# A third array for the expert sums: scatter-adds over three DRAM arrays, and their reading back one array after the other

## The chip, the cores and the metric

The kernel is one program on one core of a Trainium2 chip. Its time is device time in microseconds (us) of one execution. Five engines work side by side and meet at semaphores: TensorE (PE; its weight loads are PEld), VectorE (DVE), ScalarE (ACT), GpSimd (POOL), and SyncE (SP), which only issues DMAs here. DMAs that SP issues stand in the profile's hardware queue, those that POOL issues (the indirect ones: gathers and scatters by a list of row numbers) in its software queue.

## The reference, cut to what matters

A decoder layer on 4 x 512 tokens of 512 floats, in three stages, each with a residual and a layer norm. The third stage is where most of the change lies: every token goes to 8 of 64 experts, and its row of the result is the sum of those experts' outputs.

```
x = layernorm(x + attention_like_recurrence(x))        # stage 1, per block of 512 tokens
x = layernorm(x + one_of_4_experts(x, token_id))       # stage 2, tokens sorted by expert
w, sel = top_k(softmax(x @ gate_w.T), 8); w = w / sum(w)
for e in 64 experts (at most 128 tokens each):         # stage 3
    h = silu(x[tokens of e] @ wg[e]) * (x[tokens of e] @ wu[e])
    y[tokens of e] += w[token, e] * (h @ wd[e])
x = layernorm(x + y)
```

## The kernel before

**Stage 1** runs over the four blocks of 512 tokens. It ends, block by block, with a layer norm whose rows POOL scatters into the DRAM array `xs_d`, sorted by the expert of stage 2 (`recurrence`, the scatter is line 1458, four of 128 rows for a block). While the last block is normed, DVE also splits the weights of stage 2 into a high and a low part for PE (`low`, line 889, 128 x 2048 floats). The last of these, `low(1, ...)` at line 999, stands in DVE's queue behind a wait for the last of POOL's scale factors (`rstE_made`).

**Stage 2** runs over 19 tiles of 128 sorted rows. SP reads the first ones (lines 469 and 475) once all scatters of stage 1 have landed. Each tile's normed rows are scattered to `x2_d` for the experts, and to `y_d[0]`, which thereby holds the residual of stage 3.

**Stage 3** runs over 32 pairs of experts, written out one after the other. For pair q:

- POOL gathers the rows of pair q+4 (line 1543, one DMA for each expert), makes the weights of pair q+2 (line 1552), and then issues two scatter-adds (line 1570), one for each expert: 128 rows of 512 floats are added to rows of a DRAM array. POOL's queue is in order, so each of these waits for all before it.
- ACT copies PE's results into `obuf` (line 1401), which has two places for each expert of a pair. Before it writes place q mod 2 it waits until the scatter-add of pair q-2 has landed. Behind that in ACT's queue stand `hT` (line 1388) and the high parts of the next weights (line 1371), and behind those, on DVE, the low parts (line 1100).
- SP loads the weights some seven pairs ahead, in a ring of seven places of the SBUF array `raw`, named by `place(q)`.

**The sums** lie in two DRAM arrays, `y_d[0]` and `y_d[1]`. Two scatter-adds may name the same row, so each must wait for the landing of the one before it *on its array* (semaphores `added`). The first expert of a pair goes to array 0, the second to array 1; both experts of the last pair go to array 0:

```
def before_add(q, s):
    if isinstance(q, int) and q >= LASTQ:
        return 0, 16 * (LASTQ + 2 * (q - LASTQ) + s)
    return s, 16 * q
```

**The end.** When array 1 is complete, SP reads it back into SBUF (`yodd`, line 570) in eight DMAs of 256 rows, never more than two under way, since each waits for the one two before it. Then SP waits for array 0 and reads it in eight DMAs (line 577), four at a time. PE adds the two arrays for most of the 16 row tiles by multiplying each with the unit matrix into one PSUM bank (lines 870 and 873 for tiles 0 to 7, lines 877 and 879 for the even ones behind); DVE adds the odd ones behind tile 8 (line 1225). DVE takes the statistics of each tile (line 1231), POOL the scale, ACT the norm (line 1423), and SP writes the tile out (line 582).

**At the start**, SP fills `y_d[1]` with zeros (line 420) and then loads the blocks of stage 1 as they are needed (line 399).

Of the kernel before, what the change touches and what calls it, by code (L numbers as in the profile page):

```python
# [16 lines left out]
P = 128  # L17
# [85 lines left out]
def decoder_kernel(nc, blocks_h, x_h, wq_h, wv_h, wg_h, wo_h, par_h, tid_h, gwT_h, wffn_h, const_h, tri_h, out_h):  # L103
    with ExitStack() as ctx:
# [15 lines left out]
        y_d = [nc.dram_tensor(f"y{s}_d", [T + P, D], F32, kind="Internal").ap() for s in range(2)]  # L120
# [154 lines left out]
        yodd = raw[:, WRING:WRING + NT * D].rearrange("p (t d) -> p t d", t=NT)  # L275
        ysum = raw[:, WRING + NT * D:WRING + 2 * NT * D].rearrange("p (t d) -> p t d", t=NT)
# [49 lines left out]
        added = sems("added", 2)  # L326
# [42 lines left out]
        assert [place(q) for q in range(NP - U, NP)] == [n * WRING for n in (4, 5, 6, 0)] and NT * D == 2 * WRING  # L369
# [9 lines left out]
        def sum_of(t):  # L379
            return PB[t % PT][:, :] if on_pe(t) else ysum[:, t, :]  # L380

        def before_add(q, s):

            if isinstance(q, int) and q >= LASTQ:
                return 0, 16 * (LASTQ + 2 * (q - LASTQ) + s)
            return s, 16 * q
# [10 lines left out]
        def _(sp):  # L397
# [189 lines left out]
        def _(pe):  # L587
# [279 lines left out]
            pe.wait_ge(o_made, 2 * NP)  # L867
            for t in range(PT):
                pe.wait_ge(yo_l[t // OT % 2], 16 * (t // OT // 2 + 1))
                nc.tensor.matmul(PB[t][:, :], ident, yodd[:, t, :], start=True, stop=False)  # L870
            for t in range(PT):
                y_landed(pe, t)
                nc.tensor.matmul(PB[t][:, :], ident, ysum[:, t, :], start=False, stop=True).then_inc(sum_done, 1)  # L873
            for t in range(PT, NT, 2):
                pe.wait_ge(yn3_made, t - PT + 1)
                pe.wait_ge(yo_l[t // OT % 2], 16 * (t // OT // 2 + 1))
                nc.tensor.matmul(PB[t - PT][:, :], ident, yodd[:, t, :], start=True, stop=False)
                y_landed(pe, t)
                nc.tensor.matmul(PB[t - PT][:, :], ident, ysum[:, t, :], start=False, stop=True).then_inc(sum_done, 1)
# [3 lines left out]
        def _(dve):  # L883
# [64 lines left out]
            def recurrence(b, front, back):  # L948
# [4 lines left out]
                for m in range(KD):  # L953
# [43 lines left out]
                    if not front and m == 3:  # L997
                        dve.wait_ge(rstE_made, 4 * B)
# [156 lines left out]
            def additions(q, u):  # L1155

                for s in range(2):
                    y, n = before_add(q - U, s)
                    wait_past(dve, added[y], n + 16)
# [78 lines left out]
        def _(act_):  # L1238
# [145 lines left out]
            def pair(q, n, turn):  # L1384
# [245 lines left out]
```

## Time and profile before

| what | value |
|---|---|
| time, median of 3 runs | 777.97 us (772.74 to 779.73) |
| the profiled execution's own time | 774.62 us |
| its span, first to last instruction | 772.7 us |
| TensorE's granted clock, mean over the span | 0.949 of full speed |
| busy share: PE, DVE, POOL, ACT | 86%, 61%, 57%, 44% |
| DMA | 175.63 MB, mean 227 GB/s |

The stages are told apart by the tiles that the instructions name. Stage 1 ends at about 230 us, stage 2 at about 380 us, the pairs of stage 3 run from about 420 to 720 us, and the rest is the reading back, the last norm and the output. Times in the rows below are microseconds from the span's start. A row of the timeline has the start, the length, the engine, the line, the operation, what it writes and reads, and in brackets the idle time of the engine just before it with what ended it; "issue" stands there where nothing that the profile shows was waited for. The length of an indirect DMA on POOL is that of its issue; when it lands is another matter.

### The profile page before, as it was taken

The page shows a single profiled execution, that of the slowest core. Times are in us where ns is not written, and L with a number is a line of the kernel's source. Part 1 is how long each engine was busy: PE and PEld are TensorE (multiplying, and loading weights), DVE is VectorE, ACT ScalarE, POOL GpSimd, SP SyncE. Part 2 cuts the span into 40 slices and gives each one's busy share as a digit, 9 for nine tenths or more (in the row PEclk, how much of TensorE's full clock was granted, in tenths as well). Part 3 has the DMA queues.
Part 4 walks back from the last instruction along what each step waited for, and adds up shares of the span by engine and source line. Part 5 has one row for each costly group of instructions (what it writes and reads, how often), then busy time and mean ns, then how long its engine had stood idle before and what let it go on. Part 6 is the DMA issues. An engine that isn't in the chain of part 4 may idle for free.

```text
span 772.7 us, 10893 instructions
## 1 busy us (share of the span) xinstructions
PE 661.1 (86%) x3232; PEld 511.1 (66%) x3233; DVE 471.3 (61%) x1118; ACT 336.9 (44%) x492; POOL 439.2 (57%) x483
## 2 busy tenths in 40 slices
PE   4999999998837999999943999999998999999355
PEld 3778778777726888888832877767666766666122
DVE  4554445555653565565645988787777777775016
ACT  4133323242622333333330676666666666665106
POOL 2020421324460477677675388888888888888405
PEclk9999999999977999999965999999999999999689
DMA  9960220403318364344785899999999999996797
GB/s 359 370 258 1 80 86 0 164 1 127 147 56 324 109 236 132 126 143 141 249 303 169 266 327 347 338 337 343 342 343 343 342 344 341 342 320 100 151 307 277
DMA packets 80130, 175.63 MB, mean 227 GB/s; under 512 B 7624, under 2 KB 8142, under 8 KB 78544
## 3 DMA queue, kind: packets, MB, share of 16 engines
q1 hardware_dynamic: 60816, 125.78, 46.2%
q0 software_dynamic: 19264, 49.24, 23.5%
q8 instruction: 25, 0.41, 0.2%
q14 instruction: 25, 0.20, 0.1%
HBM read 130.54 MB, written 46.17 MB: 229 GB/s over the span
## 4 chain that ended last, share of the span: by engine, by line
DMA 39%; PE 35%; issue 10%; POOL 6%; DVE 6%; ACT 3%; POOLq 1%; SPq 1%; DVEq 0%; ACTq 0%
DMA y_d<-obuf,idx 30%; PE pb L733 13%; PE pb L608 11%; PE pb L643 3%; DMA raw<-y_d 3%; DMA raw<-wffn_h 2%; PE pb L755 2%; DMA par<-par_h 1%; PE pb L873 1%; PE pb L722 1%; POOL y_d L1570 1%; POOL rstC L1445 1%; DMA wrest<-wffn_h 1%; PE pb L749 1%; POOL xs_d L1458 1%
## 5 line engine op out<-in xcount | busy, mean ns | idle before, releaser
L608 PE MATMUL pb<-parts 128*128 128x512 f32 x576 | 138.6, 397 | 13.6 <-ACT parts L1311 10.1
L608 PEld LDWEIGHTS pb<-parts 128*128 128x128 f32 x576 | 108.4, 191 | 36.8 <-ACT parts L1311 9.7
L1570 POOL DMA_INDIRECT y_d<-obuf,idx x64 | 105.0, 1641 | 31.0 <-issue 19.4
L733 PE MATMUL pb<-parts,z_hi 128*128 x456 | 111.3, 400 | 3.5 <-issue 2.0
L733 PEld LDWEIGHTS pb<-parts,z_hi 128*128 128x128 f32 x456 | 86.0, 191 | 23.1 <-issue 5.7
L1401 ACT ACTIVATE obuf<-pb,wgt 128x512 f32<-128x512 f32 x64 | 43.5, 688 | 103.2 <-DMA y_d<-obuf,idx 73.0
L1543 POOL DMA_INDIRECT yTf<-x_d,idx x32 | 46.5, 1452 | 27.5 <-issue 16.2
L846 PE MATMUL pb<-raw,hT 128*128 128x512 f32 x108 | 52.2, 605 | 1.3 <-ACT hT L1388 1.3
L1543 POOL DMA_INDIRECT z_rawf<-x_d,idx x32 | 46.7, 1460 | 11.3 <-issue 9.4
L823 PE MATMUL pb<-parts,x_r 128*128 128x384 f32 x216 | 47.2, 340 | 0.4 <-DVE parts L1100 0.4
L889 DVE TENSOR_TENSOR parts<-raw,parts 128x2048 fp32r<-128x2048 f32 (+1 forms) x12 | 27.3, 2285 | 28.7 <-ACT parts L1311 26.1
L1376 ACT ACTIVATE x_r<-pb 128x512 fp32r<-128x512 f32 x64 | 35.2, 613 | 21.9 <-PE pb L808 21.3
L1444 POOL TENSOR_TENSOR rstE<-mvE,eps 128x1 f32<-128x1 f32 x16 | 5.0, 311 | 68.7 <-DVE mvE L1011 68.5
L1166 DVE TENSOR_TENSOR x_r<-pb,x_r 128x512 fp32r<-128x512 f32 x64 | 41.1, 683 | 1.9 <-ACT x_r L1376 1.9
L1100 DVE TENSOR_TENSOR parts<-raw,xres_r 128x1536 fp32r<-128x1536 f32 x19 | 33.3, 1753 | 13.6 <-ACT xres_r L1371 13.6
L1100 DVE TENSOR_TENSOR parts<-raw,z_hi 128x1536 fp32r<-128x1536 f32 x18 | 31.6, 1753 | 16.4 <-ACT z_hi L1371 16.4
L823 PE MATMUL pb<-xres_r,x_r 128*128 128x384 f32 x176 | 39.9, 349 | 0.0
L823 PEld LDWEIGHTS pb<-parts,x_r 128*128 128x128 f32 x216 | 39.2, 190 | 0.7 <-DVE parts L1100 0.7
L1100 DVE TENSOR_TENSOR parts<-raw,yn_r 128x1536 fp32r<-128x1536 f32 x17 | 29.8, 1753 | 13.8 <-ACT yn_r L1371 13.8
L1509 POOL TENSOR_TENSOR pw<-ebase,d 128x8 f32<-128x8 f32 x19 | 31.6, 1662 | 11.0 <-DVE d L1072 10.9
L823 PE MATMUL pb<-yn_r,x_r 128*128 128x384 f32 x168 | 37.3, 344 | 0.0
L823 PE MATMUL pb<-z_hi,x_r 128*128 128x384 f32 x168 | 37.0, 341 | 0.0
(186 smaller groups left out, 1402.7 us busy)
## 6 DMA issues: line engine op xcount, KB each, us to landing
raw<-wffn_h SPq DMA_DIRECT2D x54, 768.0 KB, 16.5
raw<-wffn_h SPq DMA_DIRECT2D x27, 512.0 KB, 17.2
raw<-blocks_h SPq DMA_DIRECT2D x8, 1024.0 KB, 6.2
wrest<-wffn_h SPq DMA_DIRECT2D x32, 256.0 KB, 15.8
raw<-y_d SPq DMA_DIRECT2D x16, 512.0 KB, 5.4
gateT<-wffn_h SPq DMA_DIRECT2D x10, 768.0 KB, 19.2
xs_d<-z_rawf SPq DMA_DIRECT2D x1, 4902.0 KB, 29.4
ubuf<-xs_d SPq DMA_DIRECT2D x19, 258.0 KB, 2.7
```

The lines of the kernel that those rows point to most:

```text
L608: last = nc.tensor.matmul(bank[:, :], w[wp][:, k, m * P:(m + 1) * P], parts[:, bass.ds((b % 2) * BLOCK + xp + k * S, S)], start=(n + k == ...
L733: last = nc.tensor.matmul(bank[:, :], rows[xp][:, k * P:(k + 1) * P], parts[:, bass.ds(e * BLOCK + wp + k * D, D)], start=(n + k == 0), st ...
L823: last = nc.tensor.matmul(PB[2 + s][:, 0:2 * FI], x3[xp][:, s, k * P:(k + 1) * P], w, start=(n + k == 0), stop=(n == 2 and k == KD - 1))
L846: nc.tensor.matmul(PB[5 + s][:, :], hT[:, s * P:(s + 1) * P], weights_at(raw, q, 2 * WUP + s * D, D), start=True, stop=False)
L889: V.tensor_tensor(parts[:, bass.ds(n * BLOCK + LO, HALF)], raw[:, bass.ds(n * BLOCK + LO, HALF)], parts[:, bass.ds(n * BLOCK + HI, HALF)], ...
L1100: V.tensor_tensor(weights_at(parts, q, s * WUP, WUP), weights_at(raw, q, s * WUP, WUP), high_of(n, s), ALU.subtract).then_inc(wl3_made, 1)
L1166: V.tensor_tensor(x3[0][:, s, :], PB[s][:, :], x3[1][:, s, :], ALU.subtract).then_inc(xl3_made, 1)
L1376: A.activation(x3[1][:, s, :], PB[s][:, :], ACT.Copy).then_inc(xh3_made, 1)
L1401: A.activation(obuf[:, u % 2, s, :], PB[5 + s][:, :], ACT.Copy, scale=wgt[:, u, s:s + 1]).then_inc(o_made, 1)
L1509: O.tensor_tensor(pw8[:, :], ebase[:, :], d8[:, :], ALU.pow).then_inc(pw_made, 1)
L1543: O.indirect_dma_start(xin[u][s], None, x2_d, bass.IndirectOffsetOnAxis(idx3[:, u, s:s + 1], 0), bounds_check=T + P - 1, oob_is_err=True). ...
L1570: O.indirect_dma_start(y_d[y], bass.IndirectOffsetOnAxis(idx4[:, u, s:s + 1], 0), obuf[:, u % 2, s, :], None, bounds_check=T + P - 1, oob_ ...
```

## The change

A third array `y_d[2]` is added. The scatter-adds of pairs 0 to 27 go round the three arrays in turn (`add_of`), so that each waits for the landing of the third one before it rather than the second. From pair 28 on the first expert goes to array 0 and the second to array 1, and both of the last pair to array 0, as before. The waits on `obuf` name other semaphores but the same scatter-adds, those of pair q-2.

Array 2 must be zero before its first scatter-add: SP waits until all of its earlier fills have landed and copies array 1, still all zeros, to array 2, DRAM to DRAM; the wait and the copy stand ahead of the loop that loads the blocks of stage 1.

Array 2 is complete after pair 26. It is read back as soon as that scatter-add has landed and the places in `raw` that it goes to are free; then array 1 when it is complete, then array 0. The eight DMAs of arrays 2 and 1 are issued without waiting for one another. On PE the tiles 0 to 7 are now made of three products each; on DVE the tiles 8 to 15 of arrays 1 and 2 are added first.

On DVE, `low(1, ...)` at the end of stage 1 now waits for the landing of the last scatter of stage 1.

```diff
-        y_d = [nc.dram_tensor(f"y{s}_d", [T + P, D], F32, kind="Internal").ap() for s in range(2)]
+        y_d = [nc.dram_tensor(f"y{s}_d", [T + P, D], F32, kind="Internal").ap() for s in range(3)]
...
+        def add_of(q, s):
+            if q < NP - U:
+                return (2 * q + s) % 3, (2 * q + s) // 3
+            done = [(2 * (NP - U) + 2 - y) // 3 for y in range(3)]
+            if q < NP - 1:
+                return s, done[s] + q - (NP - U)
+            return 0, done[0] + U - 1 + s
...
+            sp.wait_ge(init_d, 80)
+            sp.dma_start(y_d[2].rearrange("(n p) d -> p n d", p=P), y_d[1].rearrange("(n p) d -> p n d", p=P)).then_inc(init_d, 16)
             with sp.Fori(1, B) as b:
...
-            sp.wait_ge(added[1], 16 * LASTQ)
-            sp.wait_ge(dn3_done, 2 * (NP - U))
-            for n in range(NT // OT):
-                if n >= 2:
-                    sp.wait_ge(yo_l[n % 2], 16 * (n // 2))
-                sp.dma_start(yodd[:, n * OT:(n + 1) * OT, :],
-                             y_d[1][n * OT * P:(n + 1) * OT * P, :].rearrange("(n p) d -> p n d", p=P)).then_inc(yo_l[n % 2], 16)
+            for y, to, q in ((2, ytwo, NP - 6), (1, yone, NP - 4)):
+                sp.wait_ge(added[y], 16 * adds_to(y))
+                sp.wait_ge(dn3_done, 2 * q + 2)
+                for t in range(0, NT, OT):
+                    sp.dma_start(to[:, t:t + OT, :], y_d[y][t * P:(t + OT) * P, :].rearrange("(n p) d -> p n d", p=P)).then_inc(yo_l[y - 1], 16)
...
+            pe.wait_ge(yo_l[1], 16 * (NT // OT))
             for t in range(PT):
-                pe.wait_ge(yo_l[t // OT % 2], 16 * (t // OT // 2 + 1))
-                nc.tensor.matmul(PB[t][:, :], ident, yodd[:, t, :], start=True, stop=False)
+                nc.tensor.matmul(PB[t][:, :], ident, ytwo[:, t, :], start=True, stop=False)
+            pe.wait_ge(yo_l[0], 16 * (NT // OT))
+            for t in range(PT):
+                nc.tensor.matmul(PB[t][:, :], ident, yone[:, t, :], start=False, stop=False)
...
                     if not front and m == 3:
-                        dve.wait_ge(rstE_made, 4 * B)
+                        dve.wait_ge(scat1[KD - 1], 16 * B)
                         low(1, ctx_hi, 2, ctx_lo)
...
+            for t in range(PT, NT):
+                V.tensor_tensor(yone[:, t, :], yone[:, t, :], ytwo[:, t, :], ALU.add).then_inc(ysum_made, 1)
...
-                    if isinstance(q, int) and q + s == 0:
+                    if q + s == 0:
+                        pool.wait_ge(init_d, 96)
                         for o in range(3):
                             pool.wait_ge(scaty[o], 16 * tiles2[o])
-                    y, n = before_add(q, s)
-                    wait_past(pool, added[y], n)
+                    y, n = add_of(q, s)
+                    wait_past(pool, added[y], 16 * n)
```

Three places in the engines' queues show what moves. The first is POOL's queue in pairs 1 and 2: the gathers, the weights and the scatter-adds of a pair, with the semaphores that each waits for (`added0` to `added2` are the landings on the three arrays, `o_made` and `idx4_made` the results and row numbers of the pair). Before:

```order
L1543 DMA yTf<-x2_d,idx3 128x580 [waits wgt_made,tok_made,h_made]
L1543 DMA yTf<-x2_d,idx3 128x580
L1552 TENSOR_TENSOR wgt<-ebase,z_rawf 128x2 [waits xin_l3_1,xin_l3_0]
L1570 DMA y0_d<-obuf,idx4 2176x512 [waits added0,idx4_made,o_made]
L1570 DMA y1_d<-obuf,idx4 2176x512 [waits o_made,added1]
L1543 DMA z_rawf<-x2_d,idx3 128x580 [waits wgt_made,tok_made,h_made]
L1543 DMA z_rawf<-x2_d,idx3 128x580
L1552 TENSOR_TENSOR wgt<-ebase,yTf 128x2 [waits xin_l0_1,xin_l0_0]
L1570 DMA y0_d<-obuf,idx4 2176x512 [waits added0,idx4_made,o_made]
L1570 DMA y1_d<-obuf,idx4 2176x512 [waits o_made,added1]
```

The same stretch of the changed kernel:

```order
L1568 DMA yTf<-x2_d,idx3 128x580 [waits wgt_made,tok_made,h_made]
L1568 DMA yTf<-x2_d,idx3 128x580
L1577 TENSOR_TENSOR wgt<-ebase,z_rawf 128x2 [waits xin_l3_1,xin_l3_0]
L1596 DMA y2_d<-obuf,idx4 2176x512 [waits idx4_made,o_made]
L1596 DMA y0_d<-obuf,idx4 2176x512 [waits o_made,added0]
L1568 DMA z_rawf<-x2_d,idx3 128x580 [waits wgt_made,tok_made,h_made]
L1568 DMA z_rawf<-x2_d,idx3 128x580
L1577 TENSOR_TENSOR wgt<-ebase,yTf 128x2 [waits xin_l0_1,xin_l0_0]
L1596 DMA y1_d<-obuf,idx4 2176x512 [waits added1,idx4_made,o_made]
L1596 DMA y2_d<-obuf,idx4 2176x512 [waits o_made,added2]
```

Nothing has moved in POOL's queue; only the array of a scatter-add, and so the landing that it waits for, is another.

The second place is the end of SP's queue. Before (`yo_l` are the landings of array 1, `y_l` those of array 0):

```order
L570 DMA raw<-y1_d 128x2x512 [waits dn3_done,added1]
L570 DMA raw<-y1_d 128x2x512
L570 DMA raw<-y1_d 128x2x512 [waits yo_l0]
L570 DMA raw<-y1_d 128x2x512 [waits yo_l1]
L570 DMA raw<-y1_d 128x2x512 [waits yo_l0]
L570 DMA raw<-y1_d 128x2x512 [waits yo_l1]
L570 DMA raw<-y1_d 128x2x512 [waits yo_l0]
L570 DMA raw<-y1_d 128x2x512 [waits yo_l1]
L577 DMA raw<-y0_d 128x2x512 [waits added0]
L577 DMA raw<-y0_d 128x2x512 x3
```

In the changed kernel:

```order
L587 DMA raw<-y2_d 128x2x512 [waits dn3_done,added2]
L587 DMA raw<-y2_d 128x2x512 x7
L587 DMA raw<-y1_d 128x2x512 [waits dn3_done,added1]
L587 DMA raw<-y1_d 128x2x512 x7
L593 DMA raw<-y0_d 128x2x512 [waits added0]
L593 DMA raw<-y0_d 128x2x512 x3
```

Eight reads of array 2 stand ahead of those of array 1, and no read of either waits for another.

The third place is PE's queue behind the last pair (`y_l` as above). Before:

```order
L870 MATMUL pb<-raw,cst 128x512 [waits yo_l0,o_made,tok_made]
L870 MATMUL pb<-raw,cst 128x512 [waits yo_l0]
L870 MATMUL pb<-raw,cst 128x512 [waits yo_l1] x2
L870 MATMUL pb<-raw,cst 128x512 [waits yo_l0] x2
L870 MATMUL pb<-raw,cst 128x512 [waits yo_l1] x2
L873 MATMUL pb<-raw,cst 128x512 [waits y_l0] x2
```

In the changed kernel:

```order
L886 MATMUL pb<-raw,cst 128x512 [waits yo_l1,o_made,tok_made]
L886 MATMUL pb<-raw,cst 128x512 x7
L889 MATMUL pb<-raw,cst 128x512 [waits yo_l0]
L889 MATMUL pb<-raw,cst 128x512 x7
L892 MATMUL pb<-raw,cst 128x512 [waits y_l0] x2
```

Eight products of array 2 are new; those of array 1 now wait for all eight reads of it at once, where before each waited for the one that brings its tile.

## Rows read from the trace of the kernel before

**Rows 1.** Page, part 4: chain that ended last, share of the span by line

```profile
DMA y_d<-obuf,idx 30%; PE pb L733 13%; PE pb L608 11%; PE pb L643 3%; DMA raw<-y_d 3%; DMA raw<-wffn_h 2%; PE pb L755 2%; DMA par<-par_h 1%; PE pb L873 1%; PE pb L722 1%; POOL y_d L1570 1%; POOL rstC L1445 1%; DMA wrest<-wffn_h 1%; PE pb L749 1%; POOL xs_d L1458 1%
```

**Rows 2.** Stretches: PE, PEld, DVE, ACT, POOL busy us (count); clock, DMA, GB/s

```profile
500.00:600.00 100.00, 92.60 (x481) 68.90 (x480) 78.20 (x193) 62.30 (x95) 87.63 (x54) 1.00 1.07 341
744.00:756.00 12.00, 7.83 (x14) 3.52 (x15) 4.33 (x10) 0.83 (x2) 1.85 (x6) 0.72 1.02 370
```

**Rows 3.** POOL by line, 420 to 500 and 500 to 690: busy, mean ns, idle

```profile
L1570 POOL DMA_INDIRECT y_d<-obuf,idx x12 | 19.4, 1616 | 5.2 <-issue 2.8 <-DVE idx L1153 1.7 <-DVE idx L1161 0.5
...
L1570 POOL DMA_INDIRECT y_d<-obuf,idx x40 | 64.6, 1616 | 10.9 <-issue 7.8 <-DMA y_d<-obuf,idx 2.9 <-ACT obuf L1401 0.3
```

**Rows 4.** Chain in order of time, pairs 16 and 26: start, length, what

```profile
599.15 8.02 DMA y_d<-obuf,idx
...
692.97 5.59 DMA y_d<-obuf,idx
```

**Rows 5.** Timeline, 607 to 619 us: pairs 18 (scatter-adds) and 21 (weights)

```profile
607.25 0.69 ACT L1401 ACTIVATE obuf<-pb,wgt 128x512 f32<-128x512 f32 x1 [1.28 <-DMA y_d<-obuf,idx]
...
608.21 1.49 ACT L1371 ACTIVATE xres_r<-raw 128x1536 fp32r<-128x1536 f32 x1
...
609.73 1.76 DVE L1100 TENSOR_TENSOR parts<-raw,xres_r 128x1536 fp32r<-128x1536 f32 x1 [2.25 <-ACT xres_r L1371]
...
610.18 2.29 POOL L1543 DMA_INDIRECT z_rawf<-x_d,idx  x1 [0.30 <-issue]
...
618.00 1.59 POOL L1570 DMA_INDIRECT y_d<-obuf,idx  x1 [0.31 <-issue]
```

**Rows 6.** Timeline, 221 to 234 us: the last scatters of stage 1

```profile
221.69 1.05 POOL L1458 DMA_INDIRECT xs_d<-x1row,idx  x1 [0.53 <-issue]
...
224.02 2.29 DVE L889 TENSOR_TENSOR parts<-raw,parts 128x2048 fp32r<-128x2048 f32 x1 [2.58 <-POOL rstE L1446]
...
224.52 2.72 POOL L1458 DMA_INDIRECT xs_d<-x1row,idx  x1 [0.54 <-issue]
...
233.50 1.09 PE L722 MATMUL pb<-cst,yTf 128*128 128x128 f32 x4 [13.72 <-DMA yTf<-xs_d]
```

**Rows 7.** Timeline, POOL: array 0's adds of pairs 27, 28, 31 (two)

```profile
700.49 1.65 POOL L1570 DMA_INDIRECT y_d<-obuf,idx  x1 [0.20 <-issue]
...
706.38 2.60 POOL L1570 DMA_INDIRECT y_d<-obuf,idx  x1 [0.53 <-issue]
...
725.04 1.55 POOL L1570 DMA_INDIRECT y_d<-obuf,idx  x1 [2.34 <-DMA y_d<-obuf,idx]
...
732.34 1.55 POOL L1570 DMA_INDIRECT y_d<-obuf,idx  x1 [5.74 <-issue]
```

**Rows 8.** Timeline, 725 to 753 us: reading back and first sums

```profile
725.90 16.21 SPq L570 DMA_DIRECT2D raw<-y_d  x8
...
730.24 9.46 PE L870 MATMUL pb<-raw,cst 128*128 128x512 f32 x16 [10.87 <-DMA raw<-y_d]
...
742.15 10.44 SPq L577 DMA_DIRECT2D raw<-y_d  x8
...
748.17 8.99 PE L873 MATMUL pb<-raw,cst 128*128 128x512 f32 x16 [8.47 <-DMA raw<-y_d]
...
750.38 0.70 DVE L1231 BATCH_NORM_STATS2 stF<-pb 128x6 f32<-128x512 f32 x1 [37.60 <-PE pb L873]
...
751.99 0.70 DVE L1231 BATCH_NORM_STATS2 stF<-pb 128x6 f32<-128x512 f32 x1 [0.91 <-PE pb L873]
...
752.91 0.70 DVE L1231 BATCH_NORM_STATS2 stF<-pb 128x6 f32<-128x512 f32 x1
```

**Rows 9.** Timeline, start of stage 1: zero fill, and the third block's use

```profile
28.19 0.65 SPq L420 DMA_DIRECT2D y_d<-z_rawf  x1
...
92.03 1.90 ACT L1311 ACTIVATE parts<-raw 128x2048 fp32r<-128x2048 f32 x1
```

**Rows 10.** DMA issues: count, KB each, median us to landing

```profile
y_d<-z_rawf SPq DMA_DIRECT2D x1, 4352.0 KB, 21.6
```

More of the change, by code:

```diff
@@ L272, in decoder_kernel, with y0_at @@
         assert WUP <= (KD - 1) * D and max(2 * FI, 3 * P) <= D
-        yodd = raw[:, WRING:WRING + NT * D].rearrange("p (t d) -> p t d", t=NT)
-        ysum = raw[:, WRING + NT * D:WRING + 2 * NT * D].rearrange("p (t d) -> p t d", t=NT)
+        ytwo, yone = (raw[:, n * WRING:n * WRING + NT * D].rearrange("p (t d) -> p t d", t=NT) for n in (1, 3))
+        def y0_at(t, n=1):
+            at = 5 * WRING + t * D if t < NT // 2 else (t - NT // 2) * D
+            return raw[:, at:at + n * D]
         stF = sb("stF", [P, NT, 6])
@@ L325, in decoder_kernel @@
             sem(n) for n in ("ta3_done", "hT_made", "dn3_done", "o_made"))
-        added = sems("added", 2)
+        added = sems("added", 3)
         y_l, yo_l, stored = sems("y_l", NT // 4), sems("yo_l", 2), sem("stored")
@@ L367, in decoder_kernel @@
         OT = NT // 8
-        assert [place(q) for q in range(NP - U, NP)] == [n * WRING for n in (4, 5, 6, 0)] and NT * D == 2 * WRING
+        assert [place(q) for q in range(NP - 7, NP)] == [n * WRING for n in (1, 2, 3, 4, 5, 6, 0)] and NT * D == 2 * WRING
+        OT = 2
         PT = 8
@@ L379, in sum_of, with adds_to @@
         def sum_of(t):
[L380 to L386, printed above, removed]
+            return PB[t % PT][:, :] if on_pe(t) else y0_at(t)
+        def add_of(q, s):
[5 more added lines that the diff above has]
+            return 0, done[0] + U - 1 + s
+        def adds_to(y):
+            return sum(add_of(q, s)[0] == y for q in range(NP) for s in range(2))
         def wait_past(eng, s, n):
@@ L1155, in additions @@
             def additions(q, u):
-                for s in range(2):
-                    y, n = before_add(q - U, s)
-                    wait_past(dve, added[y], n + 16)
+                if q >= U:
+                    for s in range(2):
+                        y, n = add_of(q - U, s)
+                        dve.wait_ge(added[y], 16 * n + 16)
                 dve.wait_ge(tok_made, q + 1)
@@ L1224, in _ @@
                     y_landed(dve, t)
-                    V.tensor_tensor(ysum[:, t, :], ysum[:, t, :], yodd[:, t, :], ALU.add).then_inc(ysum_made, 1)
+                    dve.wait_ge(ysum_made, t - PT + 1)
+                    V.tensor_tensor(y0_at(t), y0_at(t), yone[:, t, :], ALU.add).then_inc(ysum_made, 1)
                 if 1 <= t <= NT:
@@ L1398, in pair @@
                     act_.wait_ge(dn3_done, 2 * q + s + 1)
-                    y, n = before_add(q - 2, s)
-                    wait_past(act_, added[y], n + 16)
+                    if q >= 2:
+                        y, n = add_of(q - 2, s)
+                        act_.wait_ge(added[y], 16 * n + 16)
                     A.activation(obuf[:, u % 2, s, :], PB[5 + s][:, :], ACT.Copy, scale=wgt[:, u, s:s + 1]).then_inc(o_made, 1)
@@ L1422, in _ @@
                 act_.wait_ge(rstF_made, t + 1)
-                A.activation(yodd[:, t, :], sum_of(t), ACT.Identity, scale=rstF[:, t, 0:1], bias=rstF[:, t, 1:2])\
+                A.activation(ytwo[:, t, :], sum_of(t), ACT.Identity, scale=rstF[:, t, 0:1], bias=rstF[:, t, 1:2])\
                     .then_inc(yn3_made, 1)
```

18 lines of the change are left out of this document (9 added, 9 removed).

## The prediction

> **What bounds the kernel now.** Start with the chain of waits grouped by line [rows 1]: 30% of the span lies on scatter-adds to `y_d`, more than on any other line. That reads as if the scatter-adds, each waiting for the landing before it on its array, set the pace of stage 3; a third array would then be worth a lot. The stretches say otherwise [rows 2]: in 500 to 600 us PE is busy 92.6 of 100 us and POOL 87.6, so little is left to win. The groups of POOL decide it [rows 3]: ahead of 40 scatter-adds in 500 to 690 us POOL idles 10.9 us together, 0.27 each, most of it under "issue", which is no wait; 2.9 are put down to landings. What does the chain see, then? Its links in the loop last 8.02 us [rows 4], and the timeline shows who waits for that one [rows 5]. It is issued at 599.15 (pair 16) and lands at 607.17. At 607.25 ACT, idle 1.28 for this landing, writes `obuf` for pair 18, since `obuf` has two places. Behind it in ACT's queue the high part of later weights starts at 608.21 (1.49 long), the low part on DVE at 609.73 (1.76 long, to 611.49), and the gather on POOL at 610.18 lasts until 612.47, 0.98 behind the end of DVE's work. Weights and one scatter-add later the scatter-add of pair 18 goes out at 618.00. From 599.15 to 618.00 are 18.85 us for two pairs, 9.4 a pair. So the loop closes through `obuf` and POOL's queue. The landing in it is that of pair q-2, issue to landing; the wait for the other scatter-adds on its array isn't in it.
>
> **The change part by part.**
>
> *Loop, third array.* `obuf` waits for the same scatter-adds as before and POOL's queue has the same order, so the 18.85 us stand. What can go is the idle time of POOL that is a true wait: in the late stretch 10.9 - 40 x 0.26 = 0.5 us, in 420 to 500 us 5.2 - 12 x 0.26 = 2.1 us [rows 3], together 2.6 (0.26 is my split, close to the 0.2 to 0.31 of single ones marked "issue" [rows 5, 7]). I take **-1.0**, as the early ones are put down to row numbers from DVE (1.7 and 0.5), which stay. Bounds 0 and -2.6. What is late next is `obuf`.
>
> *End of stage 1.* One scatter of the last block takes 2.72 us to issue, beside DVE's `low` (224.02 to 226.31); one ahead of it took 1.05 [rows 6]. The changed kernel holds `low` until all have landed. The scatters stand on the chain: PE idles 13.72 us for their rows and starts at 233.50. So **-1.7**, bounds -1.7 and 0 (if something else than `low` stretched it). The 2.29 us of `low` then lie beside SP's reading of the sorted rows and PE's first products; should they stretch POOL there, it has no scatter to issue yet. Behind `low` in DVE's queue stands work on results that PE hasn't made.
>
> *Start.* SP now waits for the fills before it copies array 1 to array 2 and loads blocks 1 to 3. The fill starts at 28.19 [rows 9] and lands 21.6 later [rows 10], at 49.8. The copy of 4352 KB (4.46 MB) has no row; at the 370 GB/s of the reading back [rows 2] it takes 12 us, twice that if reading and writing share the engines: ready near 74, and the third block's load some 7 us behind (an estimate from its 1 MB and those rates): 81 us. It is first used at 92.03 [rows 9]. **0**, hidden by the stage-1 work of the blocks that are there. The cover is gone if the copy takes over about 35 us, which is below 127 GB/s.
>
> *Last pairs.* From pair 28 on each scatter-add still waits for the one before it on its array, as before; the third array isn't used where the chain does bind. New is what lies beside it. Array 2's eight reads of 512 KB wait for the landing of the adds of pair 26, near 692.97 + 5.59 = 698.6 [rows 4], and for places in `raw`; all eight go out at once and need 8 x 1.4 = 11.3 us at 370 GB/s (14 with other traffic). So they lie beside the links of (27, 0) and (28, 0), which were unloaded: 700.49 to 706.38, 5.89 [rows 7]. Nearest rows for a loaded one: 7.30, from 725.04 to 732.34, beside the reads of array 1 [rows 7], and the loop's 8.02 plus the 0.95 from landing to next issue, 9.0 [rows 4]. I take 7.3, as bulk reads are what it shares engines with: 2 x 1.4 = **+2.8**. Bounds 0 and 2 x 3.1 = +6.2. The Trainium skill, "DMA: Bandwidth & Descriptors", section "Queues, rings and completion order", says that an engine goes round its queues packet by packet. By that rule the depth of a queue counts for nothing against another queue, which gives the 7.3 of two reads in flight for eight as well; the loop's 9.0 would make the whole sum some 778. What would be against it is the third rival.
>
> *Reading back.* Let R be the landing of the last add on array 1, 725.90 [rows 8]. Before: PE starts at 730.24, R + 4.3, and takes 9.46 for eight tiles as they come in, off the path; array 0 is read from 742.15, its products start at 748.17, statistics at 750.38 (R + 24.5) and 751.99, then each 0.92 later [rows 8]. Now: first landing R + 4.3, seven more at 1.4 each, so the eighth at R + 14.1. All products of array 1 wait for it and take 9.0, as the row of the other array does at a granted clock of 0.72 [rows 2, 8]: R + 23.1, and the first sum 0.9 later. Array 0 is read beside them from its last landing on (before, SP was held in the paced reads until 742.15). The gap of the first two statistics, 1.61 against 0.92, goes as well: R + 24.0 in place of R + 24.5, and 0.7: -1.2. Against it: the adds of the last pair now lie beside eight reads instead of two, one more 1.4. I take **0**, bounds -1.2 and +1.4. The eight new products of array 2 lie ahead of R + 14.1, while PE waits; the eight new sums on DVE, 8 x 0.70 = 5.6, beside the 9.0 of PE.
>
> **Sum.** -1.0 - 1.7 + 0 + 2.8 + 0 = +0.1 against the profiled execution's own 774.62 (span 772.7): **774.7 us**. The median of the runs is 777.97, 3.4 above that execution, their spread 772.74 to 779.73. Bounds together: -2.6 - 1.7 + 0 + 0 - 1.2 = -5.5, so 769.1; and 6.2 + 1.4 = +7.6, so 782.2. A change of under 1%, 7.7 us, is about what can't be told from none here.
>
> **Rivals.**
>
> *The scatter chain is the loop's bound (faster).* If landing after landing sets the pace and the links stay as they are, three arrays free the pairs to PE's need: 92.6% of 9.4 is 8.7 us a pair, 0.69 less, over some 27 pairs 18.7 us: **756**. For it: 30% of the chain [rows 1], and that ACT's wait for `obuf` ends on a landing. Against it: POOL's 0.27 of idle time is the same ahead of every scatter-add [rows 3], and pair 18's goes out when POOL is through with its gathers, not when a landing comes [rows 5]. Chance 0.15, half-way results included.
>
> *The copy is late (slower).* The wait for the fills and the copy stand ahead of the blocks in SP's queue. Zeros filled from SBUF moved 4.46 MB in 21.6 us, 206 GB/s [rows 10]; if a copy from DRAM to DRAM goes at half of it, 103 GB/s, it takes 43 us, from 49.8 to 93, and the block comes at 100 instead of 92.03: +8, **783**, and more at lower rates. It decides from 35 us on. Against it are the 370 GB/s that the engines carried elsewhere [rows 2]. Chance 0.06.
>
> *Unpaced reads starve a scatter-add (slower).* A scatter-add issued beside eight queued reads lands only behind them: then (27, 0) lands at about 713 instead of 706, +7.5, and one of the last pair some 5 later, beside array 1's. With the gains at the end of stage 1 and in the loop kept, and only the first on the path in full, **780**; with both, 784. For it: a link beside paced reads already took 7.30 against 5.89 [rows 7]. Against it: in the loop, at 341 GB/s with the engines busy throughout [rows 2], a scatter-add still landed within 8.02. Chance 0.09.
>
> **How the numbers follow.** The forecast has 0.70 with its own range 769 to 782. Range 766 to 784: the bounds, a few us toward a half-freed loop, and the two slower cases. Faster by over 1%: the first rival, 0.15. Slower by over 1%: the copy's 0.06 and half of the starving reads, 0.05, so 0.11. Within 1%: 0.74.
>
> **What would show it.** In the changed profile the scatter beside `low` should issue in about 1.05 and PE start near 231.8. POOL's idle time ahead of scatter-adds should be 0.2 to 0.3 in both stretches, and two pairs still take some 18.8 us, with ACT waiting for a landing ahead of `obuf`. SP's reads of array 2 should start near 699 and the links of (27, 0) and (28, 0) last about 7.3. PE's products of array 1 should start with the last landing of its reads, 14 us behind R, with statistics some 10 us later. The third block's first use should stay near 92. I am wrong on the loop if two pairs take under 18 us, on the tail if those two links stay at 5.9 or go beyond 9, and on the start if ACT's use of the third block moves by more than 2 us.

## The result, and the profile of the changed kernel

The changed kernel takes 771.35 us (median of 20 runs, 767.32 to 775.98) against 777.93 us (20 runs): ratio 0.9912, 95% interval 0.9895 to 0.9928. By the ratio that is 6.8 us, or 0.9%, and the interval lies wholly below 1; a change of +0.1 us was forecast. The time lies in the range given, but the gain was not foreseen.

Its first profiled execution is the longest of the 20, 775.98 us. It loses 4 us ahead of all that the change touches but the start: a group of products of stage 1 that took 3.04 us before takes 4.61, and the last block's first scatter goes out at 222.76 in place of 218.84. In a second trace of the same kernel (run e1 below, span 766.5 us) this scatter goes out at 218.95, with the same copy at the start, so the loss is not of the change. What follows compares the trace of before with this second one.

Two rows of the first trace's timeline:

```profile
148.35 4.61 PE L624 MATMUL pb<-parts 128*128 128x512 f32 x12 [1.82 <-DVE states L977]
...
222.76 1.06 POOL L1483 DMA_INDIRECT xs_d<-x1row,idx  x1 [0.54 <-issue]
```

**The loop.** A stretch of the second trace, with the columns of [rows 2]:

```profile
500.00:600.00 100.00, 100.00 (x531) 75.51 (x530) 88.21 (x212) 70.25 (x107) 84.21 (x60) 1.00 1.07 336
```

PE is busy 100.00 of 100 us, not 92.60. The scatter-adds of POOL in 500 to 690 us, as in [rows 3], with none of their idle time put down to a landing:

```profile
L1596 POOL DMA_INDIRECT y_d<-obuf,idx x42 | 68.4, 1628 | 10.7 <-issue 8.4 <-POOL wgt L1577 2.2
```

And one round of the circle of [rows 5], in the timeline of pair 17 (`obuf`, scatter-add) and the weights behind it:

```profile
582.06 1.26 ACT L1426 ACTIVATE obuf<-pb,wgt 128x512 f32<-128x512 f32 x2 [2.34 <-PE pb L866]
583.58 1.50 ACT L1395 ACTIVATE yn_r<-raw 128x1536 fp32r<-128x1536 f32 x1
585.11 1.76 DVE L1120 TENSOR_TENSOR parts<-raw,yn_r 128x1536 fp32r<-128x1536 f32 x1 [0.65 <-ACT yn_r L1395]
585.75 2.04 POOL L1568 DMA_INDIRECT yTf<-x_d,idx  x1 [0.31 <-issue]
587.80 0.74 POOL L1577 TENSOR_TENSOR wgt<-ebase,z_rawf 128x2 f32<-128x2 f32 x1
588.75 1.65 POOL L1596 DMA_INDIRECT y_d<-obuf,idx  x1 [0.20 <-issue]
```

ACT now waits for PE ahead of `obuf`, and not for a landing; both halves of the pair follow at once. The pair's first scatter-add goes out 6.7 us behind the start of its `obuf`, where it was 10.8 (pair 18 before: 605.29 to 616.05). Scatter-adds of the same place in a pair follow every 8.5 us.

**From stage to stage.** The scatter-adds of the second trace that answer to [rows 7], and those of pairs 0 and 20:

```profile
444.18 1.64 POOL L1596 DMA_INDIRECT y_d<-obuf,idx  x1 [0.20 <-issue]
...
614.21 1.64 POOL L1596 DMA_INDIRECT y_d<-obuf,idx  x1 [0.20 <-POOL wgt L1577]
...
686.19 1.65 POOL L1596 DMA_INDIRECT y_d<-obuf,idx  x1 [0.20 <-issue]
...
694.68 1.60 POOL L1596 DMA_INDIRECT y_d<-obuf,idx  x1 [3.53 <-DMA y_d<-obuf,idx]
...
703.11 1.59 POOL L1596 DMA_INDIRECT y_d<-obuf,idx  x1 [4.17 <-DMA y_d<-obuf,idx]
...
712.12 1.54 POOL L1596 DMA_INDIRECT y_d<-obuf,idx  x1 [5.56 <-ACT obuf L1426]
...
718.45 1.55 POOL L1596 DMA_INDIRECT y_d<-obuf,idx  x1 [2.94 <-DMA y_d<-obuf,idx]
...
725.90 1.55 POOL L1596 DMA_INDIRECT y_d<-obuf,idx  x1 [5.90 <-issue]
```

The links of array 0 from pair 27 on, from one issue to the next, are 8.5, 8.4, 9.0 and 6.3 us, before 5.9, 6.7, 5.9 and 6.1. The one at 712.12 names `obuf`, but that was written by 706.6; the landing of the add ahead, at 711.19, is what it followed.

| stretch | before, us | changed, us | difference |
|---|---|---|---|
| start to PE's first product of stage 2 | 233.5 | 231.7 | -1.8 |
| to the first scatter-add of pair 0 | 213.5 | 212.5 | -1.0 |
| pairs 0 to 20 | 187.7 | 170.0 | -17.7 |
| pairs 20 to 27 | 65.8 | 72.0 | +6.2 |
| pair 27 to the last scatter-add | 31.8 | 39.7 | +7.9 |
| to the first statistics | 18.0 | 19.1 | +1.1 |
| to the end of the span | 22.3 | 21.5 | -0.8 |

The sum is -6.1 us, as rounded (spans 772.7 and 766.5). The loop gives 17.7 us and the next two stretches take 14.1 of them back. In the first trace the three stretches of pairs are 169.6, 72.6 and 39.3 us, so this does not hang on the trace chosen.

**The end.** In the second trace, as in [rows 8]:

```profile
687.98 36.56 SPq L587 DMA_DIRECT2D raw<-y_d  x16
716.50 9.54 PE L886 MATMUL pb<-raw,cst 128*128 128x512 f32 x16 [6.37 <-DMA raw<-y_d]
733.37 8.55 SPq L593 DMA_DIRECT2D raw<-y_d  x8
735.54 8.57 PE L889 MATMUL pb<-raw,cst 128*128 128x512 f32 x16 [9.50 <-DMA raw<-y_d]
743.95 7.03 PE L892 MATMUL pb<-raw,cst 128*128 128x512 f32 x16
745.00 0.70 DVE L1255 BATCH_NORM_STATS2 stF<-pb 128x6 f32<-128x512 f32 x1 [4.58 <-PE pb L892]
745.86 0.70 DVE L1255 BATCH_NORM_STATS2 stF<-pb 128x6 f32<-128x512 f32 x1 [0.16 <-PE pb L892]
```

The reads of array 2 go out from 687.98, those of array 1 from 719.3; PE's products of array 1 (L889) start at 735.54, behind the last of these.

### The profile page after: what moved, and what is told of

Read it like the earlier page. It is cut to its first block, busy times and chain, and to the rows that moved or that the text cites. A ratio compares the mean times of both kernels' runs of the same rounds, so it can differ in the third digit from the quotient of the medians.

```text
span 774.2 us, 10946 instructions
## 1 busy us (share of the span) xinstructions
PE 666.4 (86%) x3248; PEld 517.0 (67%) x3249; DVE 477.4 (62%) x1126; ACT 339.7 (44%) x492; POOL 413.2 (53%) x483
## 4 chain that ended last, share of the span: by engine, by line
PE 63%; DMA 16%; POOL 6%; issue 6%; DVE 5%; ACT 3%; SPq 1%; POOLq 0%; ACTq 0%; DVEq 0%
PE pb L839 13%; PE pb L749 13%; PE pb L624 11%; DMA y_d<-obuf,idx 7%; PE pb L862 5%; PE pb L866 3%; PE pb L659 3%; PE pb L824 3%; DMA raw<-wffn_h 3%; PE pb L771 2%; DMA raw<-y_d 1%; PE pb L848 1%; DMA par<-par_h 1%; PE pb L647 1%; PE pb L889 1%
## 5 line engine op out<-in xcount | busy, mean ns | idle before, releaser
L624 PE MATMUL pb<-parts 128*128 128x512 f32 x576 | 142.0, 404 | 13.6 <-ACT parts L1335 10.0
L624 PEld LDWEIGHTS pb<-parts 128*128 128x128 f32 x576 | 110.9, 195 | 37.6 <-ACT parts L1335 9.6
L1596 POOL DMA_INDIRECT y_d<-obuf,idx x64 | 106.0, 1657 | 37.5 <-issue 18.7
L1426 ACT ACTIVATE obuf<-pb,wgt 128x512 f32<-128x512 f32 x64 | 41.3, 689 | 63.0 <-PE pb L866 53.2
L1568 POOL DMA_INDIRECT z_rawf<-x_d,idx x32 | 50.2, 1569 | 18.3 <-issue 9.9
L1187 DVE TENSOR_TENSOR x_r<-pb,x_r 128x512 fp32r<-128x512 f32 x64 | 41.3, 685 | 1.7 <-ACT x_r L1400 1.6
L839 PEld LDWEIGHTS pb<-parts,x_r 128*128 128x128 f32 x216 | 39.7, 193 | 0.6 <-DVE parts L1120 0.6
L1120 DVE TENSOR_TENSOR parts<-raw,z_hi 128x1536 fp32r<-128x1536 f32 x18 | 31.6, 1753 | 10.8 <-ACT z_hi L1395 10.8
L1534 POOL TENSOR_TENSOR pw<-ebase,d 128x8 f32<-128x8 f32 x19 | 31.6, 1661 | 11.0 <-DVE d L1092 10.9
L1294 ACT ACTIVATE x1row<-xres,rstE 128x512 f32<-128x512 f32 x16 | 13.0, 815 | 54.2 <-POOL rstE L1471 54.2
```

The lines of the kernel that those rows point to most:

```text
L624: last = nc.tensor.matmul(bank[:, :], w[wp][:, k, m * P:(m + 1) * P], parts[:, bass.ds((b % 2) * BLOCK + xp + k * S, S)], start=(n + k == ...
L839: last = nc.tensor.matmul(PB[2 + s][:, 0:2 * FI], x3[xp][:, s, k * P:(k + 1) * P], w, start=(n + k == 0), stop=(n == 2 and k == KD - 1))
L1120: V.tensor_tensor(weights_at(parts, q, s * WUP, WUP), weights_at(raw, q, s * WUP, WUP), high_of(n, s), ALU.subtract).then_inc(wl3_made, 1)
L1187: V.tensor_tensor(x3[0][:, s, :], PB[s][:, :], x3[1][:, s, :], ALU.subtract).then_inc(xl3_made, 1)
L1426: A.activation(obuf[:, u % 2, s, :], PB[5 + s][:, :], ACT.Copy, scale=wgt[:, u, s:s + 1]).then_inc(o_made, 1)
L1534: O.tensor_tensor(pw8[:, :], ebase[:, :], d8[:, :], ALU.pow).then_inc(pw_made, 1)
```

## The experiments

All are timed against the kernel before on the same chip. Theory A: with two arrays the pairs can't keep PE's 8.5 us, since a scatter-add may only follow the one before it on its array, and this link (issue, landing, next issue) is longer than that. Theory B: the pace differs from one execution to the next, whatever the arrays.

**e1, the changed kernel again** (no edit).

> The changed kernel once more, for a second trace of it. Theory A: the third array lets the pairs run at PE's pace, 8.5 us a pair, because with two arrays a scatter-add (landing 7.65 us behind its issue, and the next issue 0.95 behind that, 8.6 together) holds POOL back as soon as the pairs come every 8.5; later the weights come too slowly and the pairs slow down again. It expects 8.5 us a pair over at least pairs 0 to 16 again, first waits of ACT for loads of weights near pair 20, and the scatters of stage 1 and the start of stage 3 anywhere within some 5 us of the first trace, since those are not of the change. Theory B: the pairs' pace differs from one execution to the next whatever the arrays, and the gain lies at the end of stage 1 and in the reading back. It expects some other pace here, 9 us and more in part of the pairs.

770.14 us, ratio 0.9922 (0.9891 to 0.9953). 8.2 to 8.8 us a pair up to pair 20 (8.0 to 8.6 in the first trace), then 9.5 to 11.8; first waits for weights near pair 20. Theory A stands, theory B falls.

**e2, two arrays in turn in the changed kernel.**

```
-                return (2 * q + s) % 3, (2 * q + s) // 3
+                return s, q
...                # with it the counts, and the wait ahead of the reads of array 2
```

> The changed kernel, but its scatter-adds go to arrays 0 and 1 in turn as before; array 2 stays zero and is still filled, read back (behind the landings of pair 26) and summed. Theory A: the pairs slip from 8.5 to 9.4 us a pair within the first ten pairs, as in the kernel before, with ACT waiting for landings ahead of obuf; pairs 0 to 20 take about 187 us and not 170, and the whole is about as long as before or, with the reading of array 2 in the way of the last links, up to 8 us longer. Theory B: 8.5 us or 9.4 us by chance, and the time is that of the changed kernel within 2 us.

783.07 us, ratio 1.0061 (1.0030 to 1.0092): 1.4 to 1.5% more than the changed kernel. Pairs 0 to 20 take 188.5 us, and the slip is where it is before, 11.5 us from pair 2 to pair 3. So the third array in the loop alone is worth some 12 us; without it the rest of the change loses. How the slip comes about is in the trace of the kernel before, in POOL's timeline: the add of pair 0 on array 0, those of pairs 0, 1 and 2 on array 1, and the first of pair 3:

```profile
446.96 1.64 POOL L1570 DMA_INDIRECT y_d<-obuf,idx  x1 [0.19 <-issue]
448.90 1.57 POOL L1570 DMA_INDIRECT y_d<-obuf,idx  x1 [0.31 <-issue]
...
457.83 1.58 POOL L1570 DMA_INDIRECT y_d<-obuf,idx  x1 [0.70 <-issue]
...
467.46 1.62 POOL L1570 DMA_INDIRECT y_d<-obuf,idx  x1 [1.70 <-DVE idx L1153]
475.46 1.65 POOL L1570 DMA_INDIRECT y_d<-obuf,idx  x1 [0.20 <-issue]
```

From 448.90 to 457.83 to 467.46 are links of 8.9 and 9.6 us where PE would have the pairs come every 8.5. The idle time ahead of them grows from 0.31 to 0.70 to 1.70; the names behind it, "issue" and DVE, are not what ends it. The trace's semaphore updates show what does: the add of 448.90 has fully landed at 456.96 and that of 457.83 at 466.58, each 0.9 us ahead of the next issue. Then ACT meets `obuf`'s landing, and the circle of [rows 5] holds the pairs at 9.4 us from there on.

All the traces agree. In the four with two arrays and two places of `obuf` (before, e2, e3, e9) pair 3 comes 10.9 to 11.5 us behind pair 2, and pairs 0 to 20 take 187.5 to 188.9 us. In the nine with three arrays pairs 0 to 20 take 169.6 to 170.3.

**e3, the wait ahead of `low` alone, in the kernel before.**

```
-                        dve.wait_ge(rstE_made, 4 * B)
+                        dve.wait_ge(scat1[KD - 1], 16 * B)
                         low(1, ctx_hi, 2, ctx_lo)
```

> The kernel before with one line of the change: DVE's second split of weights at the end of stage 1 waits for the landing of the last scatter. Both theories: the third scatter of the last block issues in about 1.05 us in place of 2.72 and PE starts stage 2 about 13.1 us after the first of the four scatters instead of 14.7; the whole is 1.7 us shorter (0 to 2.5). If the gain of the whole change came from here, the time would fall by 6.

777.44 us, ratio 1.0007 (0.9983 to 1.0032). The scatter issues in 1.05 us and PE starts at 231.40, 2.1 earlier, as expected; in the whole time no gain can be seen: at most 1.3 us by the interval, less than the 1.7 expected.

**e4, three places of `obuf` in the kernel before** (the third in rows that stage 2 is done with).

```
-                    y, n = before_add(q - 2, s)
+                    y, n = before_add(q - 3, s)
-                    A.activation(obuf[:, u % 2, s, :], ...
+                    A.activation(obuf_at(q, s), ...          # place q % 3
```

> The kernel before with three places of obuf for each expert of a pair, so that ACT waits for the scatter-adds of pair q-3 and not q-2; two arrays. My first reading, that the pace of 9.4 us is set by the way from a landing through obuf back to POOL, expects 8.5 to 8.7 us a pair from here, as with the third array, and a time like the changed kernel's or better. Theory A expects that POOL is held by the landings on its two arrays instead: a link of 8.6 us and more each pair, so 8.6 to 9.0 us a pair, with idle time ahead of the scatter-adds that ends on a landing, on the order of 1 us each and not 0.3; the time falls by 0 to 5.

772.66 us, ratio 0.9954 (0.9935 to 0.9972), about half the gain of the change; 9.1 us a pair, 182.5 from pair 0 to 20. POOL's scatter-adds, 500 to 690 us, from `obuf` and from the third place:

```profile
L1573 POOL DMA_INDIRECT y_d<-obuf,idx x28 | 48.1, 1719 | 15.8 <-issue 7.0 <-DMA y_d<-obuf,idx 5.8 <-ACT obuf L1404 2.6
L1573 POOL DMA_INDIRECT y_d<-ubuf,idx x14 | 25.5, 1820 | 9.0 <-issue 5.4 <-DMA y_d<-obuf,idx 2.5 <-ACT obuf L1404 1.1
```

24.8 us of idle time ahead of 42 scatter-adds, 0.59 each, where there were 0.27. So `obuf` did hold the pairs, and as soon as it doesn't the two arrays do, as theory A says. Its numbers were a little off: it expected 8.6 to 9.0 us a pair and about 1 us of idle time. POOL's weights take 1.3 and 1.6 us there on the mean, not 0.74, so not all of the 0.6 us above 8.5 need be the links'. My first reading saw only `obuf`.

**e5 and e9, fewer weights**: 256 KB of each pair's weights not loaded from pair 7 on, in the changed kernel (e5) and in the kernel before (e9).

```
             def load_rest(q, u):
+                if isinstance(q, int) and q >= RING:
+                    sp.sem_inc(wr_l[u], 16)
+                    return
```

> The changed kernel, which leaves out the loads of 256 KB of each pair's weights (the rest of the down weights) from pair 7 on, so that its sums are others; 25 loads, 6.6 MB less. Theory C: behind pair 20 the changed kernel's pairs wait for weights, because the DMAs, at 340 GB/s from pair 2 on, bring a pair of weights and its gathers and scatters only every 9.5 to 10 us; the third array uses up the lead of seven pairs and then has nothing more to give. It expects 8.5 us a pair from 0 to 27 with next to no waits of ACT for loads of weights, pair 27 some 10 us earlier, and the whole 10 to 15 us shorter than the changed kernel (up to 6.6 MB at 340 GB/s, 19 us, were it all on the path). The rival, that the pairs behind 20 are slow for their scatter-adds (ACT or POOL held by landings) expects 10 us a pair behind 20 here too and less than 3 us of gain.

> The kernel before without the same 25 loads of 256 KB (the rest of the down weights from pair 7 on), so that its sums are others. If two arrays alone hold the pairs at 9.4 us (a link of 8.6 us that trips POOL at pairs 2 and 3, and then the way through obuf), pairs 8 to 26 stay at 9.2 to 9.5 us and the whole at -3 to +1 us of the kernel before. If the supply of weights is what holds the kernel before as well, they fall to 8.6 or less and the whole is 12 to 15 us shorter, as it was for the changed kernel.

e5: 757.44 us, ratio 0.9702 (0.9660 to 0.9744), 12.7 us less than e1 by the medians and some 17 by the ratios (the two ran on different chips). 8.4 to 8.6 us a pair from 0 to 28; pairs 20 to 27 take 59.5 us, in e1 72.0. e9: 777.01 us, ratio 0.9984 (0.9960 to 1.0009), no change. ACT's longest waits, in us in total, times and longest, first e1 and e5 in 614 to 690 us, then e9 in 600 to 690:

```profile
ACT yn_r L1395 <- DMA raw<-wffn_h: 9.5, 4, 3.0
ACT z_hi L1395 <- DMA raw<-wffn_h: 8.7, 4, 2.8
ACT xres_r L1395 <- DMA raw<-wffn_h: 8.1, 4, 2.7
```

```profile
ACT obuf L1429 <- PE pb L869: 20.7, 9, 2.3
ACT xres L1409 <- PE pb L842: 0.9, 1, 0.9
ACT xres_r L1398 <- DMA raw<-wffn_h: 0.3, 1, 0.3
```

```profile
ACT obuf L1404 <- DMA y_d<-obuf,idx: 27.5, 16, 3.5
ACT obuf L1404 <- PE pb L853: 5.0, 3, 2.3
```

The changed kernel uses up its lead of seven pairs by pair 20 and then gets pairs at the pace at which the weights land; the kernel before never waits for them. This settles where the 6.2 us of pairs 20 to 27 went.

**e6, array 2 not read back** (its reads and products left out, DVE adds array 1 to itself).

> The changed kernel without reading array 2 back: its eight reads and their eight products on PE are left out, and DVE adds array 1 to itself, so that the output lacks array 2. It prices those reads beside the last links. If they are what makes the links of (27, 0), (28, 0) and (29, 0) 8.4 to 9.0 us long in place of 5.9 to 6.7, these links fall to 6 to 7 here and the last scatter-add comes some 5 to 7 us earlier, the whole 4 to 7 us shorter than the changed kernel. If it is the loads of weights, which land late here (up to 700 and not 692), or PE's pace, the links stay above 8 and the gain is under 2.

768.85 us, ratio 0.9833 (0.9779 to 0.9887). From pair 27 to the last scatter-add 34.6 us, 5.1 less than in e1; the links behind (28, 0) are 5.8 us, the one ahead 7.4, and the first, under the last loads of weights, 9.8. The 5.1 us are one trace against one: e7 and e10, whose edit lies behind this stretch, take 43.3 and 43.4 us for it, so the reads cost 5 to 9 us here. Array 0's adds from pair 29 on:

```profile
706.96 1.59 POOL L1592 DMA_INDIRECT y_d<-obuf,idx  x1 [1.67 <-ACT obuf L1422]
...
712.76 1.54 POOL L1592 DMA_INDIRECT y_d<-obuf,idx  x1 [1.83 <-DMA y_d<-obuf,idx]
...
718.55 1.55 POOL L1592 DMA_INDIRECT y_d<-obuf,idx  x1 [1.95 <-DMA y_d<-obuf,idx]
```

**e7 and e10, waits of their own for PE's products of array 1.** Each read of tiles 0 to 7 gets a semaphore (one used before, which stands at 16 already).

```
-            pe.wait_ge(yo_l[0], 16 * (NT // OT))
             for t in range(PT):
+                pe.wait_ge(yone_l[t // OT], 32)
```

> The changed kernel, but each of PE's products of array 1 waits for the read that brings its tile and not for all eight. In the changed kernel they begin 16 us behind the last landing on array 1 and end 9 later, when the first read of array 0 has been there for 8 us. Expected: the products of array 1 follow their reads, the first statistics come within 2.5 us of the first landing of array 0, some 6 us earlier, and the whole is 4 to 7 us shorter than the changed kernel, 10 to 14 shorter than before. If the end is set by the landings of array 0 or by the norm's chain, less than 2.

> The changed kernel with a wait of its own for each of PE's products of array 1, once more and with more rounds, to compare the next two with. Expected ratio to the kernel before 0.983, within 0.004; first statistics within 2.5 us of the first landing of array 0.

e7: 768.75 us, ratio 0.9824 (0.9759 to 0.9889); e10, more rounds: 765.88 us, 0.9853 (0.9830 to 0.9876), about 5 us less than the changed kernel. The end in e10:

```profile
725.32 3.70 PE L890 MATMUL pb<-raw,cst 128*128 128x512 f32 x8 [0.52 <-DMA raw<-y_d]
729.61 3.70 PE L890 MATMUL pb<-raw,cst 128*128 128x512 f32 x8 [0.59 <-DMA raw<-y_d]
737.01 8.26 SPq L594 DMA_DIRECT2D raw<-y_d  x8
740.85 8.68 PE L893 MATMUL pb<-raw,cst 128*128 128x512 f32 x16 [7.54 <-DMA raw<-y_d]
742.96 0.70 DVE L1256 BATCH_NORM_STATS2 stF<-pb 128x6 f32<-128x512 f32 x1 [0.57 <-PE pb L893]
```

The products of array 1 are done before array 0 is there, and statistics start 2.1 us behind its first product; the last scatter-add (729.53) to the first statistics is 13.4 us, not 19.1.

**e8, e11, e12: array 2's reads held back**, all with the waits of e7: one at a time, two at a time, or all at once behind the last load of weights.

```
+                    if y == 2 and t:                          # e8
+                        sp.wait_ge(yo_l[1], 16 * (t // OT))
+                    if y == 2 and t > OT:                     # e11, two semaphores in turn
+                        sp.wait_ge(at, was + 16 * (t // OT // 2))
+                if y == 2:                                    # e12, ahead of the eight reads
+                    up_landed(NP - 1, 0)
+                    up_landed(NP - 1, 1)
+                    down_landed(NP - 1)
```

> As the one ahead, and the reads of array 2 one at a time, each waiting for the one before. If a queue of unpaced reads is what stretches the last links, they fall from 8.4 to 9.0 us to about 7 and the whole is 3 to 5 us shorter than with the waits alone; if it is the bytes of the reads and of the late weights, and not how many are under way, the links stay near 8.5 and the time within 1.5 us.

> As the one ahead, and the reads of array 2 two at a time. One at a time gave the shortest chain of last links (36.6 us from pair 27 to the last scatter-add, against 39.7 and 43.3 unpaced), but its reads ended 5 us behind the end of the scatter-adds on array 1 and held those of array 1 back. If that is the trade, two at a time end their reads by 722, ahead of the last add on array 1, and keep the last links at 36 to 38 us: 2 to 5 us shorter than the unpaced one. If the difference of the two unpaced traces was chance, the time is the same within 2.

> As e10, and the reads of array 2, all at once, wait until the last load of weights has landed (near 700 instead of a start near 690). If the reads harm by delaying the last weights, pairs 28 to 31 get them some 3 us earlier and the last scatter-add comes 2 to 4 us earlier; the reads then lie beside (28, 0) to (30, 0) and stretch these. If the links alone matter, the time is as e10 within 2, or up to 3 longer.

e8: 777.39 us, ratio 0.9964 (0.9940 to 0.9988): 8.6 us longer than e7 where 3 to 5 less, or no change, was expected. From pair 27 to the last scatter-add it takes 36.6 us, but its last read of array 2 lands at 738.7 and array 1's begin at 734.9. e11: 765.63 us, 0.9854 (0.9833 to 0.9875), the time of e10; from pair 27 to the last scatter-add 38.5 us against 43.4 in e10 (39.7 in e1), but array 1's reads begin 4.4 us ahead of that scatter-add, where in e10 they begin 7.9 ahead. e12: 767.74 us, 0.9884 (0.9862 to 0.9906), some 2 us slower than e10; 40.9 us for the same stretch. So no way of holding the reads back pays: what the links win, the reading loses. The expectations for e8 and e11 missed.

Of the kernels that leave nothing out, that of e10 (and e7) and that of e11 are the best, 1.5% faster than the kernel before.

## Why the prediction was wrong, step by step

**Loop, third array (-1.0, bounds 0 and -2.6): wrong, the step that failed.** I wrote that the wait for the other scatter-adds on an array isn't in the circle, because POOL hardly idles ahead of scatter-adds and `obuf` closes the circle by itself. Both observations hold, in the 9.4 us state. But that state is what the two arrays drive the kernel into: at 8.5 us a pair a link on one array (8.6 to 9.6) is too long, POOL falls behind at pairs 1 and 2, and from then on `obuf` holds the pairs so far apart that most links fit and leave little trace (one that doesn't: 0.67 us of idle time for a landing at 644.06). The kernel before shows 8.5 us a pair in its first two pairs and the 11.3 us from pair 2 to 3; I had read the middle of the loop alone. Two pairs now take 17.0 us, below the 18 named as the sign of being wrong. The loop gained 17.7 us to pair 20. With the 6.2 given back to the weights it is -11.5 to pair 27. That the time still lies in the range is luck: this term left its bounds one way, and the last pairs left theirs the other way. The first rival, 18.7 us at 0.15, had the mechanism nearly right; it lacked the weights and the end.

**Where part of the 0.9 us a pair may lie.** In the kernel before, POOL's weights take 0.74 us up to the round of pair 2 and 2.00 from that of pair 3 on:

```profile
463.05 0.74 POOL L1552 TENSOR_TENSOR wgt<-ebase,yTf 128x2 f32<-128x2 f32 x1
...
473.26 2.00 POOL L1552 TENSOR_TENSOR wgt<-ebase,yTf 128x2 f32<-128x2 f32 x1
```

The long ones lie beside DVE's low part (L1100), which reads two operands in SBUF; the short ones lie beside a DVE operation that reads one of its two from PSUM, PE's result memory (L1166, in the changed kernel L1187). The Trainium skill, "SBUF — State Buffer", section "SBUF: two separate sides", says that a DVE operation with two SBUF inputs and a GpSimd operation that reads SBUF take turns at a shared port pair for whole instructions. The rows agree with it. So the slip changed the phase between two engines, and with it POOL's work by 1.26 us a pair. That this keeps the circle at 9.4 us is argued; no run moves that phase alone.

**End of stage 1 (-1.7): seen in the trace, not in the time.** PE started 1.8 us earlier, 2.1 in e3; e3's time fell by at most 1.3.

**Start (0): right.** The copy left at 49.86, landed 16.4 us later, inside my 12 to 24; ACT used the third block at 92.10 (it was 92.03):

```profile
49.86 0.64 SPq L463 DMA_DIRECT2D y_d<-y_d  x1
...
92.10 1.91 ACT L1335 ACTIVATE parts<-raw 128x2048 fp32r<-128x2048 f32 x1
```

**Last pairs (+2.8, bounds 0 and +6.2): mechanism right, size wrong.** +7.9. I gave the reads 14 us beside two links of 7.3; they took 28 (688 to 716), while the last weights were still landing until 699.7, and lay beside three links of 8.5, 8.4 and 9.0. Without the reads (e6) the stretch is still 2.7 us longer than before; the rest is theirs, 5.1 us against e1. I had also taken it that depth in another queue costs a scatter-add nothing. The links behind the first were 8.4 and 9.0 us (e1) and 10.4 and 8.2 (e10) beside unpaced reads, and 7.7 and 6.7 beside two at a time (e11). That fits a cost of depth, but the paced reads are also spread over more time (31 us in e11, 28 in e1), and no run separates the two. The Trainium skill, "DMA: Bandwidth & Descriptors", section "Queues, rings and completion order", says that an engine goes round its queues packet by packet; no run here shows how the packets lay on the engines.

**Reading back (0): near.** From R, the landing of the last add on array 1 (719.3), PE's products of array 1 start at R + 16.2 (I had R + 14.1) and the statistics at R + 25.7 (R + 24.0); from the last scatter-add they came 1.1 us later than before. What I did not ask is what the wait for all eight reads costs: with waits of their own the statistics follow the last scatter-add in 13.4 us, and the kernel is some 5 us faster (e10).

**Rivals.** The late copy didn't happen. Starving reads did in part: links of 9.0 us, but no scatter-add waited for a whole row of reads.

## What to carry to other kernels

A wait that doesn't show in the steady state may be what put the kernel into that state: look at the first rounds of a loop, before the pace settles, and compare the length of each link with the pace of the engine that would bound next. A circle found in a trace may account for the pace seen and still not be the only one: e4 opened it and met the next limit at once. And a faster loop draws on the same DMAs: ask how many rounds of lead the loads have and at which pace they come, before counting the gain to the loop's end.

## What the runs showed of the hardware

Three things were unexpected. The share of the chain that lies on scatter-adds is no measure of what they cost: two executions of the changed kernel, PE full in both, give 7% and 26% (page, part 4, first and second trace; the kernel before has 30% [rows 1]):

```profile
PE pb L839 13%; PE pb L749 13%; PE pb L624 11%; DMA y_d<-obuf,idx 7%; PE pb L862 5%; PE pb L866 3%; PE pb L659 3%; PE pb L824 3%; DMA raw<-wffn_h 3%; PE pb L771 2%; DMA raw<-y_d 1%; PE pb L848 1%; DMA par<-par_h 1%; PE pb L647 1%; PE pb L889 1%
```

```profile
DMA y_d<-obuf,idx 26%; PE pb L749 13%; PE pb L624 11%; PE pb L659 3%; DMA raw<-wffn_h 2%; POOL wgt L1577 2%; PE pb L839 2%; PE pb L771 2%; DMA raw<-y_d 2%; DMA par<-par_h 1%; PE pb L889 1%; PE pb L738 1%; POOL rstC L1470 1%; PE pb L765 1%; PE pb L892 1%
```

The DMAs carried some 340 GB/s in the loop (500 to 600 us) at either pace of the pairs: 341 GB/s at 9.4 us [rows 2], 336 at 8.5 (e1), 335 at 8.5 with 256 KB less to load for each pair (e5).

And a scatter-add of 128 rows of 512 floats into DRAM has a long way back. With the DMAs at 340 GB/s it landed 7.5 to 8.8 us behind its issue (before, pairs 1 to 25), behind the last loads of weights 4.7 to 6.6 (pairs 27 to 31), and an issue that waited for it came another 0.8 to 1.0 us later.
